# Layer 0's router logits moved into the output projection

**Profiler page.** The page is one execution under the profiler, slowest core; times in us unless marked ns, Lnnn a source line. Parts: engine busy times, 40 slices in busy tenths (PEclk is TensorE's granted clock), DMA queues, the critical chain, the costliest instruction groups (busy, mean ns, idle before and its releaser), DMA issues. The chain is left out here.

```text
span 819.5 us, 15514 instructions
## 1 busy us (share of the span) xinstructions
PE 749.0 (91%) x5278; PEld 656.3 (80%) x5292; DVE 542.7 (66%) x1276; ACT 388.1 (47%) x844; POOL 384.4 (47%) x395
## 2 busy tenths in 40 slices
PE   5889999999999999999979987999398999999996
PEld 3668999998889999989979855666377888788885
DVE  4577777777777777777466657785773854755454
ACT  4465666666656666656643222332362444322221
POOL 1476777677777776776400002151200342456551
PEclk9999999999999999999999977999789999999998
DMA  8100000000000000000020084996000200233331
GB/s 315 71 11 12 11 10 0 9 10 10 10 10 10 10 5 4 10 1 1 1 85 20 27 242 136 279 289 205 1 0 1 66 1 21 66 127 117 111 104 52
DMA packets 25459, 50.58 MB, mean 62 GB/s; under 512 B 4665, under 2 KB 16057, under 8 KB 24770
## 3 DMA queue, kind: packets, MB, share of 16 engines
q1 hardware_dynamic: 22914, 41.54, 16.3%
q0 software_dynamic: 2496, 8.39, 3.3%
HBM read 47.79 MB, written 2.13 MB: 61 GB/s over the span
## 5 line engine op out<-in xcount | busy, mean ns | idle before, releaser
L484 PE MATMUL o_ps<-wv_t,ckv 128*128 128x128 f32 x1152 | 152.1, 277 | 4.8 <-DVE outT L540 4.8
L484 PEld LDWEIGHTS o_ps<-wv_t,ckv 128*128 128x128 f32 x1152 | 138.5, 192 | 11.0 <-issue 10.5
L628 POOL TENSOR_SCALAR wide<-wide,rinv 128x128 f32<-128x128 f32 (+7 forms) x128 | 95.4, 746 | 100.7 <-DVE rinv L525 100.7
L585 ACT ACTIVATE wide<-s_ps,nmax 128x128 f32<-128x128 f32 (+7 forms) x128 | 94.9, 741 | 49.8 <-DVE nmax L532 48.3
L532 DVE CUSTOM_DVE_ANT_0 s_ps<-s_ps,mask_w 128x128 f32<-128x128 f32 (+7 forms) x128 | 96.8, 756 | 11.5 <-PE s_ps L461 8.6
L609 POOL TENSOR_TENSOR ckvT<-tok_T 128x512 f32<-128x512 f32 x64 | 82.4, 1288 | 10.4 <-DVE tok_T L513 10.4
L474 PE MATMUL t_ps<-ident,wide 128*128 128x128 f32 x576 | 83.9, 273 | 1.7 <-POOL wide L628 1.5
L572 ACT ACTIVATE wv_t<-t_ps 128x512 f32<-128x512 f32 (+3 forms) x128 | 65.9, 515 | 40.1 <-PE t_ps L474 39.7
L619 POOL TENSOR_TENSOR qk_lo<-ckvT,qk_hi 128x512 fp32r<-128x512 f32 x64 | 81.9, 1281 | 6.1 <-ACT qk_hi L551 6.1
L474 PEld LDWEIGHTS t_ps<-ident,wide 128*128 128x128 f32 x576 | 69.3, 140 | 12.4 <-POOL wide L628 2.9
L461 PE MATMUL s_ps<-qk_hi 128*128 128x256 f32 (+2 forms) x192 | 76.2, 397 | 2.3 <-ACT wide L585 1.6
(11 more groups left out here) (335 smaller groups left out, 1880.2 us busy)
## 6 DMA issues: line engine op xcount, KB each, us to landing
e_up<-in_w_up SPq DMA_DIRECT2D x16, 768.0 KB, 5.4
e_dn<-in_w_dn SPq DMA_DIRECT2D x16, 384.0 KB, 6.3
wu<-in_w_up SPq DMA_DIRECT2D x14, 256.0 KB, 3.2
w_qk<-in_wq_split SPq DMA_DIRECT2D x16, 128.0 KB, 2.2
wo<-in_wo_p SPq DMA_DIRECT2D x1, 2048.0 KB, 13.3
wd<-in_w_dn SPq DMA_DIRECT2D x14, 128.0 KB, 2.7
outT<-in_L_wmod SPq DMA_DIRECT2D x3, 512.0 KB, 5.9
wide<-in_wmod_p SPq DMA_DIRECT2D x1, 1536.0 KB, 6.3
```

Source lines behind the costliest of these rows:

```text
L484: mm = pe.matmul(o_ps[:, 0:P], ckv[:, kb, :], probsT[tv % 2][:, kb, :], start=(kb == 0), stop=(kb == tv))
L585: act.activation(out, view, ACT.Exp, bias=nmax[:, i % 4:i % 4 + 1], scale=-1.0, accum_out=rowsum[:, i % 4:i % 4 + 1]).then_inc(exp_done, 1)
L628: pool.tensor_scalar(p, p, rinv[:, t1 % 4:t1 % 4 + 1], 1.0, ALU.mult, ALU.mult).then_inc(norm_done, 1)
```

**Old kernel.**

| what | value |
|---|---|
| time, median of 3 runs | 823.95 us (816.7 to 824.13) |
| time of the profiled execution | 821.42 us |
| its span | 819.5 us |
| TensorE busy | 749.0 us (91%) |
| VectorE busy | 542.7 us (66%) |
| ScalarE busy | 388.1 us (47%) |
| mean granted TensorE clock | 0.970 |
| output projection's last product to the router's first | 469.0 to 473.2 us |

**Computes.**

```python
x = x + ga * attention(h) @ wo            # output projection, gate, residual
h = _layernorm(x, axis=-1) * (1 + cb) + sb
logits = h @ router_w.T                   # 1024 x 64
probs = jax.nn.softmax(logits, axis=-1)
wts, idx = jax.lax.top_k(probs, 8)
wts = wts / jnp.sum(wts, axis=-1, keepdims=True)
# pos = rank of a token within its expert; tokens with pos >= 32 are dropped
```

**Change tried.** The logits of tile t-2 are computed in `output0` behind the transpose of tile t-1, into two PSUM banks that are opened there. Idle products (a product of the identity with itself into a bank no longer needed) are put before the last transpose and before the last tile's logits. VectorE takes the maximum and the shift by halves of four tiles at the end of `output0`; the exponential stays in `route0`, in two halves, and now stands ahead of the copies that make `s_wide` for the modulation products.

```diff
+    def open_banks(self, nc, modv):
+        self.shifted = modv[:, 0:NT * E0].rearrange("p (n e) -> p n e", e=E0)
+        self.banks = ExitStack()
+        self.logits = [self.banks.enter_context(nc.psum_tensor(f"r_logits{i}", [P, 512], F32))[:, 0:NT // 2 * E0].rearrange("p (n e) -> p n e", e=E0)
+                       for i in range(2)]
...
 def output0(...)                              # TensorE
+                def logits(t):
+                    if t == 0:
+                        pe.wait_ge(loaded, 16 * 5)
+                    pe.wait_ge(norm_sems.copied, turns + t + 1)
+                    for k in range(KD):
+                        mm = pe.matmul(routing.logits[t // 4][:, t % 4, :], hT[:, k, t * P:(t + 1) * P], routing.rw[:, k, :],
+                                       start=(k == 0), stop=(k == KD - 1))
+                    if t % 4 == 3:
+                        mm.then_inc(routing.logits_ready, 1)
...
                     if t >= 1:
                         turn(t - 1)
+                    if t >= 2:
+                        logits(t - 2)
+                idle_products(pe, ps[0], ident, 10)
                 turn(NT - 1)
+                logits(NT - 2)
+                idle_products(pe, ps[0], ident, 4)
+                logits(NT - 1)
...                                            # VectorE, behind its loop over the tiles
+                for j in range(2):
+                    four = slice(NT // 2 * j, NT // 2 * (j + 1))
+                    dve.wait_ge(routing.logits_ready, j + 1)
+                    dve.tensor_reduce(routing.nmax[:, four], routing.logits[j], AX, ALU.max, negate=True).then_inc(routing.max_done, 1)
+                    dve.wait_ge(routing.max_done, j + 1)
+                    dve.tensor_tensor(routing.shifted[:, four, :], routing.logits[j], routing.nmax[:, four].unsqueeze(2).to_broadcast([P, NT // 2, E0]),
+                                      ALU.add).then_inc(routing.shifted_done, 1)
...
 def route0(...)                               # TensorE
-                for n in range(NT):
-                    for k in range(KD):
-                        mm = pe.matmul(logits[:, n, :], hT[:, k, n * P:(n + 1) * P], rw[:, k, :], start=(k == 0), stop=(k == KD - 1))
-                mm.then_inc(logits_ready, 1)
                 pe.wait_ge(wide_done, KD)
...                                            # ScalarE
+                for j in range(2):
+                    four = slice(NT // 2 * j, NT // 2 * (j + 1))
+                    act.wait_ge(routing.shifted_done, j + 1)
+                    act.activation(ex[:, four, :], routing.shifted[:, four, :], ACT.Exp).then_inc(exp_done, 1)
                 for k in range(KD):
                     act.activation(s_wide[:, k, :], s_col[:, 1, k:k + 1].to_broadcast([P, P]), ACT.Copy).then_inc(wide_done, 1)
-                act.wait_ge(shifted_done, 1)
-                act.activation(ex[:], shifted[:], ACT.Exp).then_inc(exp_done, 1)
...                                            # VectorE
-                dve.wait_ge(logits_ready, 1)
-                after(dve.tensor_reduce(nmax[:], logits, AX, ALU.max, negate=True))
-                dve.tensor_tensor(shifted[:], logits, nmax[:].unsqueeze(2).to_broadcast([P, NT, E0]), ALU.add).then_inc(shifted_done, 1)
-                dve.wait_ge(exp_done, 1)
                 for n in range(NT):
+                    dve.wait_ge(exp_done, n // 4 + 1)
                     ins = dve.max(top[:, n, :], ex[:, n, :])
```

More of the change, by code:

```diff
@@ L659, in __init__ @@
         self.ones_b, self.before_b = sb("ones_b", [P, P], BF16), sb("before_b", [P, P], BF16)
+        self.nmax = sb("r_nmax", [P, NT])
+    def open_banks(self, nc, modv):
[3 more added lines that the diff above has]
+                       for i in range(2)]
+        self.logits_ready, self.max_done, self.shifted_done = (nc.alloc_semaphore("r0_" + n) for n in ("logits_ready", "max_done", "shifted_done"))
 def output0(nc, src, done_sems, norm_sems, stats, mv, modv, outT, wo, gate, x_res, scale, shift, routing, ident, eps_col):
+    routing.open_banks(nc, modv[0])
     with ExitStack() as ctx:
@@ L795, in sem @@
             return nc.alloc_semaphore("r0_" + n)
-        rw, ones_b, before_b, tok_id, wmod = routing.rw, routing.ones_b, routing.before_b, routing.tok_id, routing.wmod
-        hT, loaded, h_stored = routing.hT, routing.loaded, routing.h_stored
+        ones_b, before_b, tok_id, wmod = routing.ones_b, routing.before_b, routing.tok_id, routing.wmod
+        loaded, h_stored = routing.loaded, routing.h_stored
         s_wide = sb("s_wide1", [P, KD, P])
         mod_ps = [ctx.enter_context(nc.psum_tensor(f"mod1_ps{i}", [P, 512], F32)) for i in range(3)]
-        nmax, total, inv = sb("r_nmax", [P, NT]), sb("r_total", [P, NT]), sb("r_inv", [P, NT])
-        shifted, ex, marked = sb("r_shifted", [P, NT, E0]), sb("r_ex", [P, NT, E0]), sb("r_marked", [P, NT, E0])
+        total, inv = sb("r_total", [P, NT]), sb("r_inv", [P, NT])
+        ex, marked = sb("r_ex", [P, NT, E0]), sb("r_marked", [P, NT, E0])
         top = sb("r_top", [P, NT, K0])
@@ L806, in route0 @@
         wts, rest1, rest2 = sb("r_wts", [P, NT, E0]), sb("r_rest1", [P, NT, E0]), sb("r_rest2", [P, NT, E0])
-        ps = [ctx.enter_context(nc.psum_tensor(f"r_ps{i}", [P, 512], F32)) for i in range(4)]
-        (logits_ready, shifted_done, exp_done, step_done, chosen_done, pos_ready, place_done, turned, zeroed,
+        ps = [ctx.enter_context(nc.psum_tensor(f"r_ps{i}", [P, 512], F32)) for i in range(3)]
+        (exp_done, step_done, chosen_done, pos_ready, place_done, turned, zeroed,
          pos_copied, wide_done, mod_ready, mod_copied) = (
-            sem(n) for n in ("logits_ready", "shifted_done", "exp_done", "step_done", "chosen_done", "pos_ready",
+            sem(n) for n in ("exp_done", "step_done", "chosen_done", "pos_ready",
                              "place_done", "turned", "zeroed", "pos_copied", "wide_done", "mod_ready", "mod_copied"))
-        logits = ps[0][:].rearrange("p (n e) -> p n e", n=NT)
-        pos = ps[1][:].rearrange("p (n e) -> p n e", n=NT)
+        pos = ps[2][:].rearrange("p (n e) -> p n e", n=NT)
         def piece(i):
@@ L851, in _ @@
                 for n in range(NT):
-                    mm = pe.transpose(ps[2 + n // 4][0:E0, (n % 4) * P:(n % 4 + 1) * P], place[:, n, :], ident[:])
+                    mm = pe.transpose(ps[n // 4][0:E0, (n % 4) * P:(n % 4 + 1) * P], place[:, n, :], ident[:])
                     if n % 4 == 3:
@@ L867, in _ @@
                     act.wait_ge(zeroed, 1)
-                    act.activation(posT[0:E0, j * 512:(j + 1) * 512], ps[2 + j][0:E0, :], ACT.Copy).then_inc(pos_copied, 1)
+                    act.activation(posT[0:E0, j * 512:(j + 1) * 512], ps[j][0:E0, :], ACT.Copy).then_inc(pos_copied, 1)
             @block.gpsimd
@@ L2095, in rest @@
         route0(nc, load, pw, routing, s_col, modv[1][:], info, place, posT, ident)
+        routing.banks.close()
         experts0(nc, src, load, pw, norm_sems, stats, mv, routing.h_rows, place, info, load.slot_c, load.own, posT, modv[1][:], row(0, 5), x_res, eps_col)
```

**Forecast.** TensorE was taken to bound the output projection, then a chain of handovers; a 4.4 us later block, VectorE's 2.3 us gain spent waiting and position products 1 to 3.5 us late summed to about +2 us: 826 us, range 819 to 832.

**Outcome.** The kernel needs nearly the same time, 0.4% more.

The changed kernel takes 823.57 us in the median of 20 runs (819.91 to 827.39), the kernel before 820.46 us in 20 runs (815.36 to 824.13). The ratio is 1.004, with a 95% interval of 1.0025 to 1.0055: the change costs about 3.1 us. The profiled execution of the changed kernel, one of its quickest, took 820.73 us with a span of 818.9 us.

What follows compares the result with a forecast made beforehand.

Steps and rivals of the forecast that it cites:

- The sum: Whole kernel: the forecast's net change of about +2 us, giving 826 us; within 1% had chance 0.85.
- the delay of the position products: Router's block: position products follow the modulation products in program order and start 1 to 3.5 us later than before.
- Five tiles of logits in the saturated loop: Output projection: five of eight logits tiles fall where TensorE is saturated, adding 2.0 us.
- The block's start: Router's block: begins 4.4 us later, near 477.5 us, after added logits and a 2.4 us tail behind the last transpose.
- The top-8 search: Router's block: the search starts near 479.4 us instead of 481.71, a gain of 2.3 us.
- the exponential's table load of 1.28 us: Head of the router's block, ScalarE: the load, once hidden behind the logits, lies open for 1.28 us.
- the modulation products would start 1 us later: Router's block: they start near 480.4 us instead of 479.36, because their copies queue behind both exponentials.
- the weight loads also start 4.4 us later: Router's block: the weight loads, which fill the DMA engines (0.93 of 490 to 500), start 4.4 us later.
- the slower outcome of 834 us: Modulation wholly at low clock, first expert gathers delayed a further 4 to 6 us; slower by over 1% had chance 0.10.
- a wholly slow modulation: Router's block: modulation products run wholly at the low clock, taking about 10 us instead of 7.75.

**Why the prediction was right in its time and wrong in its path.**

**The cause of the measured loss of 3.1 us.** The change makes the router's block start 4.27 us later, and the loads of the expert and projection weights start with that block. They now keep the DMA engines full for nearly 5 us past the issue of the first expert gather (DMA share 0.90 up to 499 us, the issue at 494.15), and the gather, issued at the same point as before, takes 6.99 us instead of 4.64 us to arrive. The expert blocks then start 2.5 us late, the fifth block's weights are asked for 2.25 us late, and the last block's products begin 3.13 us late. With 1,728 KB of those loads left out (layer 1's bias and expansion weights, zeros in their place) the changed kernel took 820.38 us and the kernel before 820.45 us: the difference was gone.

The Trainium skill ("DMA: Bandwidth & Descriptors", section "Queues, rings and completion order") says that each DMA engine takes turns between the queues that have work for it, a packet at a time. By that rule a gather on another queue would not have to wait for all earlier loads. The trace with ScalarE's copies put back in front agrees: the gather, issued at 494.42 us, had its rows used at 502.67 us, while the last load, issued at 484.84 us, took 19.8 us to land, until about 504.6 us. No run here shows the turns themselves. Even so the gather was not quick: from issue to use it took 7.0 to 8.3 us beside full loads and 4.0 us without.

**The sum.** Forecast were +2 us, measured were +3.1 us. The forecast of 826 us stood on a first median of 823.95 us for the kernel before; over 20 runs that is 820.46 us, so the sum was 1.1 us too small, on a base 3.5 us too high. That the sum came near is luck: the delay of the position products that made up its 2 us did not happen, and a delay at the first gather that stood outside the sum took its place.

**Terms that held.** Five tiles of logits in the saturated loop were put at +2.0 us, from half of their 6.40 us at the low clock; the seventh transpose came 2.01 us later. The block's start was put 4.4 us later; it came 4.27 us later. The top-8 search was to gain 2.3 us, with the exponential's table load of 1.28 us lying open at the head of the block; it gained 2.57, and the table load does lie there.

**The step that failed.** The prediction said that the modulation products would start 1 us later, run longer at the low clock, and so bring the position products 1 to 3.5 us late; this was to be the loss. They started 0.59 us later and took 7.08 us instead of 7.75, so the position products began 0.07 us earlier than before. The clock was mis-sized: before, the granted clock was at 0.50 (1.2 GHz) from 474 to 484 us; after, behind 3.76 us of idle TensorE, it was 0.90 in 476 to 478 us, 0.50 in 478 to 480, 0.74 in 480 to 482 and 1.00 (2.4 GHz) from 482 until the products had ended. That the order on ScalarE delays the router was true: with ScalarE's two copies put back ahead of the exponentials the products took 5.39 us and the position products came 3.4 us earlier. But the median fell by only 1.0 us, which is within the noise, since the gather still waited for the DMA engines: issued 2.0 us earlier, its rows were used 0.7 us earlier.

**The step that was named and not summed.** That the weight loads also start 4.4 us later was listed as a fact, and its effect on the gather was put at nothing in the sum; it stood only in the slower outcome of 834 us, as 4 to 6 us beside a wholly slow modulation. The effect was real and smaller, 2.5 us at the gather. The trace before showed why it had to count: TensorE already waited 0.67 us for that gather, so the gather was already the last to arrive. Of the loads' 4.27 us, 2.48 reached the gathered rows.

**What stays open.** With only the weight loads of the kernel before held back by 2.74 us, the gather landed 3.1 us later, but the median rose by 1.3 us, with an interval from 0 to 3.2 us. The last expert block began 3.7 us later in its profile, and up to layer 1's experts nothing of that was given back; but the last stage, from those experts to the end, took 131.4 us, the shortest of the eight profiles (131.4 to 134.6 us). Whether the low median is chance or this stage is not known. That the changed kernel's expert loop takes 0.9 us more (58.1 against 57.2 us) lies within what the profiles of all the runs scatter (57.2 to 58.8 us).

**What to carry to other kernels.**

Moving work across the end of a block also moves every load that the next block issues first: follow those loads to the transfer that is waited for behind them before counting the compute that was saved. Work that is put into a stage where the engine is saturated costs its full time there, even at the faster clock; here five tiles cost 2.0 us. It pays only if what it frees lies on the path, and here the top-8 search came 2.6 us sooner while the products behind it and the gather did not. A transfer that something waits for before the change, if only 0.67 us, is already on the path, and delaying the loads beside it is passed on, here 2.5 us of 4.3.

**What the runs showed of the hardware.**

A small gather on GpSimd's queue is slowed by a stream of loads on the synchronous queue: 3.9 to 4.0 us from issue to use with the engines drained, 7.0 to 8.3 us with them full. Moving 1,728 KB of loads behind the first gather only handed the delay to the third one and made the kernel before 3.7 us slower.

The granted clock differs between executions in the same place: in 422 to 430 us it was 0.79 in one and 1.00 in the other of the two profiled executions, over identical instructions, and the stretch from the projection's first product to the first transpose took 17.73 or 16.24 us. Which of the two it is does not follow the kernel: with layer 1's loads moved behind the first gather, the kernel before had 1.00 there and the changed kernel 0.79. Two single profiles can thus differ by half of this change's effect with no cause in the code.
